# A graph-attention and expert-FFN kernel: ScalarE copies node rows and stages scores, a merge is one product and one addition, and an expert's parameters are loaded apart from its bias

**Profile.** One profiled execution on the slowest core, in us unless ns is written; L12 is line 12 of the kernel. 1 busy time (PEld: TensorE's weight loads), 2 busy tenths in 40 slices (PEclk: granted clock), 3 DMA queues, 4 the chain that ended last, 5 costly groups with the idle time before them and its releaser, 6 DMA issues. The chain is left out here.

```text
span 2263.1 us, 53804 instructions
## 1 busy us (share of the span) xinstructions
PE 1699.5 (75%) x15576; PEld 1518.5 (67%) x15576; DVE 1762.0 (78%) x5235; ACT 922.8 (41%) x1962; POOL 1176.2 (52%) x1182
## 2 busy tenths in 40 slices
PE   0192787787777878777787857378989889987898
PEld 0071666666666667666666646278989889887898
DVE  8772888888888888888888886777677776777775
ACT  0023665656555656565556525222212222222222
POOL 0126777776666666666666000125454555455554
PEclk9995888988898888887888965589999999999999
DMA  6323444444443444444434051524333342334322
GB/s 150 22 104 103 113 112 113 113 114 100 100 103 98 101 100 103 100 101 99 103 95 104 3 180 60 151 89 125 90 116 106 103 128 77 103 103 133 122 86 49
DMA packets 236460, 230.52 MB, mean 102 GB/s; under 512 B 139946, under 2 KB 195393, under 8 KB 236222
## 3 DMA queue, kind: packets, MB, share of 16 engines
q0 software_dynamic: 53760, 148.33, 23.9%
q1 hardware_dynamic: 143582, 79.21, 12.9%
q10 hardware_dynamic: 38912, 0.50, 1.0%
HBM read 194.80 MB, written 35.79 MB: 102 GB/s over the span
## 5 line engine op out<-in xcount | busy, mean ns | idle before, releaser
L753 POOL DMA_INDIRECT big<-table,edge_src x784 | 741.6, 946 | 328.3 <-issue 230.7
L822 PE MATMUL sum_ps<-wrow,onehot 128*128 128x260 f32 x1952 | 592.5, 456 | 227.0 <-DVE wrow L927 226.9
L822 PEld LDWEIGHTS sum_ps<-wrow,onehot 128*128 128x128 f32 x1952 | 421.8, 227 | 310.0 <-issue 178.7
L768 ACT ACTIVATE dist<-iota_row,minus 128x128 bf16<-128x128 f32 x976 | 291.7, 387 | 370.5 <-DVE minus L958 361.6
L1640 ACT ACTIVATE hid<-hid_ps,prm_sb 128x256 f32<-128x256 f32 x448 | 187.9, 470 | 601.5 <-PE hid_ps L1652 571.9
L927 DVE SCALAR_TENSOR_TENSOR wrow<-weight_ps,big 128x1040 f32<-128x1040 f32 x244 | 300.4, 1232 | 32.2 <-issue 27.2
L1650 PE MATMUL hid_ps<-xe_top,w_top 128*128 128x256 f32 x896 | 258.2, 288 | 39.7 <-DVE w_rest L1561 25.8
L1596 POOL DMA_INDIRECT xin<-xr,from_row x112 | 148.4, 1325 | 262.1 <-POOLq L1082 216.5
L1650 PE MATMUL y_ps<-w_top,hid_top 128*128 128x256 f32 x896 | 262.8, 293 | 2.9 <-DVE hid_rest L1561 2.9
L1651 PE MATMUL y_ps<-w_top,hid_rest 128*128 128x256 f32 x896 | 257.4, 287 | 0.0
L1652 PE MATMUL y_ps<-w_rest,hid_top 128*128 128x256 f32 x896 | 257.2, 287 | 0.0
(11 more groups left out here) (256 smaller groups left out, 2847.4 us busy)
## 6 DMA issues: line engine op xcount, KB each, us to landing
big<-in_L_ffn_W SPq DMA_DIRECT2D x32, 1024.0 KB, 8.1
big<-table,edge_src POOLq DMA_INDIRECT x784
b_sb<-in_L_ffn_b SPq DMA_DIRECT2D x56, 128.0 KB
big<-in_x SPq DMA_DIRECT2D x9, 768.0 KB, 12.3
table<-hx SPq DMA_DIRECT2D x24, 264.0 KB, 2.2
xr<-xn SPq DMA_DIRECT2D x6, 903.0 KB
big<-in_x SPq DMA_DIRECT2D x6, 896.0 KB, 10.3
out_x<-big SPq DMA_DIRECT2D x6, 896.0 KB
```

Source lines behind the costliest of these rows:

```text
L753: pool.indirect_dma_start(chunks_in[:, c % PLACES_IN, t, :], None, table, bass.IndirectOffsetOnAxis(ap=src_all[:, c, t:t + 1].bitcast(U32) ...
L768: last = nc.scalar.activation(dist[:, j, t, :], iota_row[:, :], ACT.Abs, bias=minus[:, b, j, t:t + 1])
L822: last = nc.tensor.matmul(sum_ps[:, j % 2, 0:ROW], onehot[:, b, j, t, :], wrow[:, j, t, :, :].rearrange("p h c -> p (h c)"), start=(t == 0 ...
```

**Starting point.**

| what | value |
|---|---|
| median of 3 runs | 2258.98 us (2256.4 to 2259.49) |
| profiled execution, its time | 2264.81 us |
| profiled execution, its span | 2263.1 us |
| VectorE (DVE) busy | 1762.0 us, 78% |
| TensorE (PE) busy | 1699.5 us, 75% |
| GpSimd (POOL) busy | 1176.2 us, 52%; 784 gathers of L753 |
| ScalarE (ACT) busy | 922.8 us, 41% |
| products of L927, one per step | 244, thus 61 groups of 4 |

**Task.**

```python
# 6250 nodes of 256 columns, 100000 edges sorted by dst; 4 heads of 64
h = (x @ W).reshape(N, HEADS, HEAD_DIM)
a_src = jnp.einsum('nhd,hd->nh', h, att_src)
a_dst = jnp.einsum('nhd,hd->nh', h, att_dst)
e = jax.nn.leaky_relu(a_src[src] + a_dst[dst], NEG_SLOPE)
m = jax.ops.segment_max(e, dst, num_segments=N)
e = jnp.exp(e - m[dst])
alpha = e / jax.ops.segment_sum(e, dst, num_segments=N)[dst]
out = jax.ops.segment_sum(alpha[:, :, None] * h[src], dst, num_segments=N)
...
# then, on the normalised rows, 2 of 8 experts (256 -> 1024 -> 256) per node
xe = xn[None, :, :] * ln_g[:, None, :] + ln_b[:, None, :]
h = jax.nn.gelu(jnp.einsum('end,edh->enh', xe, W1) + b1[:, None, :], approximate=False)
y = jnp.einsum('enh,ehd->end', h, W2) + b2[:, None, :]
out = (weights[:, :, None] * sel).sum(axis=1)
```

**Modification.** In the attention stage ScalarE, no longer VectorE, copies the scores of a group's edges into the staging tile, and the nodes' rows into `known`; `known` now holds the row that later steps write to (`cur`) and the old maximum beside it, so the separate copy into `cur` is gone. A merge was four operations, one a head, each a product and an addition with PSUM; now one product over all four heads (`scale`), which waits for no sum, and one addition of the sums. VectorE's order within the period is set anew around them. In the experts' stage the parameters (`prm`) get a semaphore apart from the bias (`b2`); their load waits for the gelu of the slot before last, not for the slot's output; TensorE's transpose waits for neither, VectorE waits for each at its use, and the output of a slot is taken between the two splits of the following slot's weights.

```diff
@@ -629,7 +629,7 @@
             HT = HS * T
             D8 = 2 * H
             TURN = 6
-            LINKS = 17
+            LINKS = 15
             chunks_in = big[:, 0:PLACES_IN * T * TROW].rearrange("p (n t c) -> p n t c", n=PLACES_IN, t=T)
 
             src_all = edge_src
@@ -646,8 +646,9 @@
             absent = sb("absent", [P, HS])
             cand = sb("cand", [P, HS, H])
             cand2 = sb("cand2", [P, HS, H])
-            known = sb("known", [P, HS, D8])
-            cur = sb("cur", [P, HS, D8])
+            known = sb("known", [P, HS, D8 + H])
+            cur = known[:, :, 0:D8]
+            old_max = known[:, :, D8:]
             best = sb("best", [P, H, HS])
             highest = sb("highest", [P, H, HS])
             old = sb("old", [P, H, HS])
@@ -681,6 +682,8 @@
             hot_dist = sem("hot_dist")
             hot_made = sem("hot_made")
             a_s_staged = sem("a_s_staged")
+            chunks_seen = sem("chunks_seen")
+            recalled = sem("recalled")
             asT_made = sem("asT_made")
             onehot_copied = sem("onehot_copied")
             ohT_made = sem("ohT_made")
@@ -698,6 +701,7 @@
             rows_weighted = sem("rows_weighted")
             summed = sem("step_summed")
             merged = sem("merged")
+            scaled = sem("scaled")
             block = st.enter_context(nc.Block())
 
             LOOP0, LOOPS = 2, (NH - 1 - 2 - 2) // TURN
@@ -760,6 +764,33 @@
 
             @block.scalar
             def _(act):
+                win_regs = [act.alloc_register(f"recall_win{j}") for j in range(HS)]
+                pos_regs = [act.alloc_register(f"stage_place{j}") for j in range(HS)]
+
+                def stage_scores(g, b):
+
+                    act.load(pos_regs, ring_i[0:1, bass.ds(HS * g, HS)])
+                    need = act.value_load(await_i[0:1, bass.ds(HS * g + HS - 1, 1)], min_val=1, max_val=CHUNKS)
+                    act.wait_ge(chunks_ready, need)
+                    act.sem_inc(chunks_seen, 1)
+                    mine = [act.snap(reg, min_val=0, max_val=PLACES_IN - 1) for reg in pos_regs]
+                    for j in range(HS):
+                        last = nc.scalar.activation(a_s[:, b, :, j, :],
+                                                    chunks_in[:, bass.ds(mine[j], 1), :, ROW:].rearrange("p o t h -> p (o t) h"),
+                                                    ACT.Copy)
+                    last.then_inc(a_s_staged, 1)
+
+                def recall_nodes(g):
+
+                    act.load(win_regs, win_i[0:1, bass.ds(HS * g, HS)])
+                    mine = [act.snap(reg, min_val=0, max_val=NW) for reg in win_regs]
+                    if later(g, 1):
+                        act.wait_ge(cur_made, g)
+                    for j in range(HS):
+                        last = nc.scalar.activation(known[:, j, :].rearrange("p (a h) -> p a h", h=H)[:, 0:3:2, :],
+                                                    dm[:, bass.ds(mine[j], 1), :].rearrange("p o (a h) -> p (o a) h", h=H), ACT.Copy)
+                    last.then_inc(recalled, 1)
+
                 def mark_edges(g, b):
 
                     act.wait_ge(minus_made, g + 1)
@@ -793,6 +824,7 @@
                 def period(k, m):
                     marks, maxima, sums = stages(k)
                     if marks:
+                        stage_scores(k + 2, m % 2)
                         mark_edges(k + 2, m % 2)
                     if maxima:
                         b = (m + 1) % 2
@@ -807,6 +839,8 @@
                     if maxima:
                         act.wait_ge(score_made, k + 2)
                         nc.scalar.activation(wgt, score[:, :, :, :], ACT.Exp).then_inc(weights_made, 1)
+                    if marks:
+                        recall_nodes(k + 2)
 
                 periods(act, period)
 
@@ -928,30 +962,31 @@
                                                    chunks_in[:, bass.ds(place, 1), :, 0:ROW].rearrange("p o t (h c) -> p (o t) h c", h=H),
                                                    ALU.min, ALU.mult).then_inc(rows_weighted, 1)
 
-                def merge(k, j, w, b):
+                def merge(k, j, w):
+
+                    dve.wait_ge(summed, HS * k + j + 1)
+                    dve.wait_ge(scaled, HS * k + j + 1)
+                    a = acc[:, bass.ds(w, 1), :].rearrange("p o c -> p (o c)")
+                    nc.vector.tensor_tensor(a, a, sum_ps[:, j % 2, 0:ROW], ALU.add).then_inc(merged, 1)
+
+                def scale(k, j, w, b):
 
                     if j == 0:
                         dve.wait_ge(shrink_made, k + 1)
-                    dve.wait_ge(summed, HS * k + j + 1)
                     if later(k, 1) or j >= 1:
                         dve.wait_ge(merged, HS * k + j)
-                    for h in range(H):
-                        cols = slice(h * (HD + 1), (h + 1) * (HD + 1))
-                        a = acc[:, bass.ds(w, 1), cols].rearrange("p o c -> p (o c)")
-                        last = nc.vector.scalar_tensor_tensor(a, a, shrink[:, b, j, h:h + 1], sum_ps[:, j % 2, cols],
-                                                              ALU.mult, ALU.add)
-                    last.then_inc(merged, 1)
-
-                def stage_scores(g, m):
+                    a = acc[:, bass.ds(w, 1), :].rearrange("p o (h c) -> p (o h) c", h=H)
+                    nc.vector.tensor_tensor(a, a, shrink[:, b, j, :].unsqueeze(2).to_broadcast([P, H, HD + 1]), ALU.mult
+                                            ).then_inc(scaled, 1)
+
+                def load_steps(g, m):
+
+                    dve.load(pos_regs[m % 3], ring_i[0:1, bass.ds(HS * g, HS)])
+                    dve.load(win_regs[m % 3], win_i[0:1, bass.ds(HS * g, HS)])
+
+                def offset_windows(g, m):
 
                     b, r = m % 2, m % 3
-                    dve.load(pos_regs[r], ring_i[0:1, bass.ds(HS * g, HS)])
-                    need = dve.value_load(await_i[0:1, bass.ds(HS * g + HS - 1, 1)], min_val=1, max_val=CHUNKS)
-                    dve.wait_ge(chunks_ready, need)
-                    mine = places(r)
-                    for j in range(HS):
-                        last = copied(a_s[:, b, :, j, :], chunks_in[:, bass.ds(mine[j], 1), :, ROW:].rearrange("p o t h -> p (o t) h"))
-                    last.then_inc(a_s_staged, 1)
                     dve.wait_ge(edges_loaded[r], 16 * 3 * HS * (g // RING + 1) if isinstance(g, int) else loads_of(g, m))
                     if later(g, 2):
                         dve.wait_ge(hot_made, g - 1)
@@ -977,19 +1012,11 @@
                     nc.vector.tensor_tensor(seg16[:, :, :, 2, 0:H], seg_r[:, :, :, :], seg16[:, :, :, 1, 0:H],
                                             ALU.subtract).then_inc(seg_made, 1)
 
-                def recall_nodes(g, m, link):
-
-                    dve.load(win_regs[m % 3], win_i[0:1, bass.ds(HS * g, HS)])
-                    mine = windows(m % 3)
-                    for j in range(HS):
-                        last = copied(known[:, j, :], dm[:, bass.ds(mine[j], 1), :].rearrange("p o c -> p (o c)"))
-                    link(last)
-                    link(nc.vector.tensor_copy(cur[:, :, 0:H], known[:, :, 0:H]))
-
                 def find_maxima(g, mine, link):
                     resets = reset_j[:, bass.ds(g, 1), :, :].rearrange("p o h j -> p (o h) j")
                     flat_resets = reset_j[:, bass.ds(g, 1), :, :].rearrange("p o h j -> p (o h j)")
                     dve.wait_ge(win_made, g + 1)
+                    dve.wait_ge(recalled, g + 1)
                     nc.vector.tensor_scalar(absent[:, :], win_ps[:, :, H], BIG, -BIG, ALU.mult, ALU.add)
                     link(nc.vector.tensor_tensor(cand[:, :, :], win_ps[:, :, 0:H], known[:, :, 0:H], ALU.add))
                     link(nc.vector.tensor_tensor(cand2[:, :, :], cand[:, :, :],
@@ -997,7 +1024,7 @@
                     link(nc.vector.scalar_tensor_tensor(cand[:, :, :], cand2[:, :, :], SLOPE, cand2[:, :, :], ALU.mult, ALU.max))
 
                     link(nc.vector.tensor_tensor(best[:, :, :], cand[:, :, :].rearrange(by_head),
-                                                 known[:, :, H:].rearrange(by_head), ALU.max))
+                                                 old_max.rearrange(by_head), ALU.max))
                     link(nc.vector.tensor_tensor_scan(highest[:, :, :].rearrange("p h j -> p (h j)"),
                                                       flat_resets,
                                                       best[:, :, :].rearrange("p h j -> p (h j)"), -BIG, ALU.add, ALU.max))
@@ -1011,7 +1038,7 @@
                     link(nc.vector.tensor_tensor(old[:, :, 1:], highest[:, :, 0:HS - 1], resets[:, :, 1:], ALU.add))
                     nc.vector.tensor_copy(cur16[:, :, 0, :], cur[:, :, :])
                     keep(1)
-                    link(nc.vector.tensor_tensor(best[:, :, :], old[:, :, :], known[:, :, H:].rearrange(by_head), ALU.max))
```

(48 more changed lines are left out.)

**After the run.** The kernel now needs 5.3% less time.

The changed kernel takes 2138.88 us (2137.53 to 2140.31) where the one before took 2258.64 us beside it: a ratio of 0.9471, 95% interval 0.9455 to 0.9488. It is 120 us faster; 2154 us was forecast.

A forecast was written before the change was run, and what follows sets the result against it. VectorE's fixed order was taken to set the attention stage's pace after 500 us, with GpSimd's gathers the next limit. 2259 - 75 (attention) - 30 (experts) = 2154 us, 8 times in 10 between 2105 and 2212.

The forecast's parts named there:

- The row that was scaled to 58 us: Experts' stage: TensorE's transposes wait 36.7 us for parameter and bias loads between 1700 and 2250 us; some 58 over 865 us.
- The way to the other side: Attention stage: ScalarE's copies make its chain longest, a period grows half a microsecond, experts gain nothing: 2290 us; slower given 0.06.

**Why the prediction was right.**

**The main cause.** The change makes the kernel 120 us faster, some 100 of them in the attention stage, because 2.1 us of small copies per group of four steps left VectorE, which had set the pace there; the gathers of GpSimd set it now. With the copies alone put back on VectorE the kernel took 2223.0 us instead of 2138.9, and a group 17.3 us instead of 15.9. With half of the gathers left out, the changed kernel fell to 2087.4 us and 15.2 us per group, while the kernel before stayed at 2262.7 us against 2261.8. So the limit did pass from VectorE to the gathers. TensorE's mean granted clock between 500 and 1000 us rose from 0.86 to 0.90, but that cannot carry the gain: in the kernel before VectorE's merges waited 0.2 us for TensorE's sums in 700 us.

**VectorE's period.** The prediction took 18.0 us per group as VectorE's period after 500 us, and 2.2 us off it, from the copies' busy time and the issue time before them: 15.8 us, just under the 16.0 of the gathers. Between 500 and 1000 us the first merges of successive groups start 18.0 us apart in the kernel before, 17.6 with the copies alone put back on VectorE, and 15.5 with half of the gathers left out. So the 18.0 was right, and the copies are worth 2.1 us. The 0.3 us by which 15.8 was too high comes from the new order, the merge and the dropped copy into `cur`, 0.4 us together, which the sum put at nothing. That the gathers would be the next limit held: the changed kernel takes 16.2 us per group in that stretch.

**The term that was too small.** The prediction counted 75 us in the attention stage: 84 us from the gathers still to be issued after 500 us, at 1.24 us in place of 1.40, less 9 us since the two limits lie close. The last gather did come 74.7 us earlier, but that agreement is luck: with the old merge put back in the changed kernel it came 84.4 us earlier, so what took the 9 us was not the nearness of the limits but gathers that take longer beside the new merge, 8.8 us in all (the last section). And the stage ends with the last merge, which came 105.1 us earlier. While VectorE set the pace, the gathers ran ahead of it as far as the ring of 16 places allowed, and 66.4 us lay between the last of them and the last merge; now the consumers wait for gathers, and it is 36.0 us. The other runs agree: 61 to 71 us where VectorE set the pace, 38 us in the one with the old merge, where the gathers did. The backlog that a full ring holds was left out of the sum: 30 us. The sum came within 15 us of the measured time in part because this error and that of the experts' stage have opposite signs.

**The merge.** It was priced at no gain, since two operations at the 425 ns of a 256-wide one cost what the four old ones do. They measured 426 and 416 ns, against 0.86 us for the four, and with the old merge in place the changed kernel took 2130.6 us. Moving the product off the wait for TensorE bought nothing where the gathers set the pace; what it is worth where VectorE does, no run shows.

**The experts' stage.** The prediction counted 30 us there, half of the 58 us that the waits of TensorE's transposes for the parameter and bias loads seemed worth over the stage. With the change in this stage alone the kernel before became 17 us faster (a ratio of 0.9914, 0.9901 to 0.9928), and from the first gelu to the last the changed kernel takes 21 us less. The row that was scaled to 58 us, the wait of the transposes' weight loads, comes to 52.5 us over the whole stage, that of their products to 46.6. With these waits gone, TensorE waits for VectorE before the hidden products instead, mostly where the weights of a new expert are split (50.0 us where it was 25.8).

**The way to the other side** was that ScalarE's chain would become the longest. ScalarE took 66.4 us of copies in 61 groups, 1.1 us each, and still waits 258.1 us in the stage for chunks to land. What cost VectorE 2.1 us per group, issue included, costs ScalarE 1.3 with the 15.0 us of issue before them, in time in which it had been waiting for VectorE.

**What to carry to other kernels.**

Where one engine sets a pipeline's pace, take the saving per round times the rounds, but only down to the next engine's rate, and read that rate from a stretch in which that engine runs freely (here from 300 to 500 us, before VectorE held it back). The change itself can move that rate, as here from 1.24 to 1.26 us. Then look at both ends: a producer held back by a full ring leaves a backlog behind its last item, and that goes too once the producer becomes the limit. Small copies cost their issue time as well as their busy time, so it is worth asking which engine is waiting anyway.

**What the runs showed of the hardware.**

An operation of VectorE with both inputs in SBUF slowed some of GpSimd's gathers. From the timeline of the changed kernel, start and duration in us:

```profile
909.92 0.43 DVE L979 TENSOR_TENSOR acc<-acc,shrink 128x260 f32 x1
909.98 1.19 POOL L757 DMA_INDIRECT big<-table,edge_src  x1 [0.30 <-issue]
...
912.73 0.94 POOL L757 DMA_INDIRECT big<-table,edge_src  x1 [0.30 <-issue]
912.87 0.41 DVE L979 TENSOR_TENSOR acc<-acc,shrink 128x260 f32 x1
```

The gather that begins inside the product of a merge takes 1.19 us, the one that is under way when the product begins 0.94 us. Between 500 and 800 us 13 of 238 gathers took over 1.0 us, and each of them overlaps such a product: 9 of them began within it, out of 18 gathers that did, and in the other 4 the product began 0.70 to 0.87 us into the gather. So not every meeting costs, and when the gather begins decides: over the three traces that have this product, 110 of the 111 gathers that began 0.06 to 0.25 us after its start took over 1.0 us, and none of the 69 that began later in it. With the old merge, which reads its sums from PSUM in the same operation, none of 241 was slow, and the gathers took 741.6 us in place of 750.4. All four kernels with the old merge have a mean of 946 ns per gather; the three with the new one have 957, 961 and 965 ns. That the product is the cause rests on these comparisons; that the 8.8 us are the difference in the end time is likely, since the gathers set the pace, but the two kernels were not timed side by side. The Trainium skill, in "SBUF — State Buffer", section "Who interferes with whom", states that a VectorE instruction with two SBUF inputs contends with a GpSimd instruction that reads SBUF. This trace agrees for some of the meetings, with 1.19 against 0.94 us; which part of a gather it is that reads SBUF, no run here shows.
